# Gated cross attention: first k-step in column halves, W x gate weights behind the scores, batch 0 through DRAM

### Which function is being tuned?

```python
memory_proj = einsum('bme,de->bmd', memory, W_mem)
scores = einsum('bnd,bmd->bnm', hidden_states, memory_proj) / sqrt(D)
attn = softmax(scores)
memory_context = einsum('bnm,bmd->bnd', attn, memory_proj)
gate_input = concatenate([hidden_states, memory_context], axis=-1)
gate = sigmoid(einsum('bnf,df->bnd', gate_input, W_gate) + b_gate)
fused = hidden_states + gate * memory_context
return fused * rsqrt(mean(fused ** 2) + 1e-6) * norm_w
```

### What does the change do?

- The first k-step of x and of the upper gate weights (`wg1`) is loaded, split and multiplied in two halves of 256 columns, and right behind it stand the first k-step's gate products of tiles 2 and 3, which `gate_x` did before. `WARM_UP` goes from 10 to 7 products.
- ctxt of batch 0 is loaded ahead of `wg2`.
- Both `gate_weights` stand behind the scores and write the banks of `work[0]` and `work[1]`; they wait for the exponentials that read those banks.
- The remainders of `wg2` move from DVE to POOL; POOL makes the remainders of ctx of batch 0 after those of x of batch 1.
- The transposes on PE and the identity matrix are gone: all four tiles of batch 0 go through DRAM in two pairs, each stored and loaded before the next.

The diff, cut to its core:

```diff
-        wgm_bank = [gate[2], gate[3]]
+        wgm_bank = [work[0], work[1]]
...
-        WARM_UP = 10
+        WARM_UP = 7
...
-            for k in range(KD):
+            sp.dma_start(xt_raw[:, 0, FIRST], x_t[0, :, 0, FIRST]).then_inc(xt00_loaded, 16)
+            sp.dma_start(wm_raw[:, 0, :], w_mem[:, 0, :]).then_inc(wm_loaded[0], 16)
+            sp.dma_start(wgt_raw[:, 0, FIRST], w_gate_t[:, 0, FIRST]).then_inc(wg10_loaded, 16)
+            sp.dma_start(xt_raw[:, 0, SECOND], x_t[0, :, 0, SECOND]).then_inc(xt0_loaded[0], 16)
+            sp.dma_start(wgt_raw[:, 0, SECOND], w_gate_t[:, 0, SECOND]).then_inc(wg1_loaded[0], 16)
+            for k in range(1, KD):
                 sp.dma_start(xt_raw[:, k, :], x_t[0, :, k, :]).then_inc(xt0_loaded[k], 16)
                 sp.dma_start(wm_raw[:, k, :], w_mem[:, k, :]).then_inc(wm_loaded[k], 16)
                 sp.dma_start(wgt_raw[:, k, :], w_gate_t[:, k, :]).then_inc(wg1_loaded[k], 16)
+            load_ctxt(0)
             for i in range(2):
                 ks = slice(KD + 2 * i, KD + 2 * i + 2)
                 sp.dma_start(wgt_raw[:, ks, :], w_gate_t[:, ks, :]).then_inc(wg2_loaded[i], 16)
-            load_ctxt(0)
             load_ctx(0)
             load_xt(1)
             sp.dma_start(wmt_raw[:, :, :], w_mem_t).then_inc(wmt_loaded, 16)
             load_ctxt(1)
             load_ctx(1)
-            store_blocks(0, 0)
-            load_moved(0, 0)
+            for h in range(TN // PAIR):
+                store_blocks(0, h)
+                load_moved(0, h)
...
             remainders_of_ctxt(0)
-            remainders_of_ctx(0)
+            for k in range(KD):
+                pool.wait_ge(wg2_hi_done, k + 1)
+                remainder(wg2_lo[:, k, :], wgt_raw[:, KD + k, :], wg2_hi[:, k, :], wg2_ready, 1)
             pool.wait_ge(consts_done, 2)
             remainders_of_xt(1)
+            remainders_of_ctx(0)
             remainders_of_ctxt(1)
...
             ctxt_first_parts(0)
             for e in range(KE):
                 xw_first_part(0, e)
+            wg2_first_parts()
             ctx_first_parts(0)
-            wgm_first_part(0)
             for n in range(TN):
                 exponentials(0, n)
-            wgm_first_part(1)
+            for e in range(KE):
+                wgm_first_part(e)
             xt_first_parts(1, range(KD))
-            ctxt_first_parts(1)
+            for n in range(TN):
+                pt_first_part(0, n)
             act.wait_ge(wmt_loaded, 16)
             for e in range(KE):
                 nc.scalar.activation(wmt_hi[:, e, :], wmt_raw[:, e, :], ACT.Copy, scale=0.5)\
                     .then_inc(wmt_hi_done, 1)
-            for n in range(PAIR, TN):
-                pt_first_part_from_bank(n)
-            for n in range(PAIR):
-                pt_first_part(0, n)
+            ctxt_first_parts(1)
             for e in range(KE):
                 xw_first_part(1, e)
...
+            def first_xw(k, cols, start, x_hi, x_ready, count):
+                pe.wait_ge(x_hi, count)
+                for e in range(KE):
+                    es = slice(e * P, (e + 1) * P)
+                    nc.tensor.matmul(xw_bank[e][:, cols], wm_hi[:, k, es], xt_hi[:, 0, k, cols],
+                                     start=start, stop=False)
+                pe.wait_ge(wm_ready, k + 1)
+                for e in range(KE):
+                    es = slice(e * P, (e + 1) * P)
+                    nc.tensor.matmul(xw_bank[e][:, cols], wm_lo[:, k, es], xt_hi[:, 0, k, cols],
+                                     start=False, stop=False)
+                pe.wait_ge(x_ready, count)
+                for e in range(KE):
+                    es = slice(e * P, (e + 1) * P)
+                    last = nc.tensor.matmul(xw_bank[e][:, cols], wm_hi[:, k, es], xt_lo[:, 0, k, cols],
+                                            start=False, stop=k == KD - 1)
+                    if k == KD - 1:
+                        last.then_inc(xw_done, 1)
+
+            def first_gates(k, cols, start, w_hi, w_ready, count):
+                pe.wait_ge(w_hi, count)
+                for n in range(2):
+                    ns = slice(n * P, (n + 1) * P)
+                    nc.tensor.matmul(gate[n][:, cols], xt_hi[:, 0, k, ns], wg1_hi[:, k, cols],
+                                     start=start, stop=False)
+                for n in range(2):
+                    ns = slice(n * P, (n + 1) * P)
+                    nc.tensor.matmul(gate[n][:, cols], xt_lo[:, 0, k, ns], wg1_hi[:, k, cols],
+                                     start=False, stop=False)
+                pe.wait_ge(w_ready, count)
+                for n in range(2):
+                    ns = slice(n * P, (n + 1) * P)
+                    nc.tensor.matmul(gate[n][:, cols], xt_hi[:, 0, k, ns], wg1_lo[:, k, cols],
+                                     start=False, stop=False)
...
             def first_products():
...
+                pe.wait_ge(wm0_hi_done, 1)
+                first_xw(0, FIRST, True, xt00_hi_done, xt00_ready, 1)
+                first_gates(0, FIRST, True, wg10_hi_done, wg10_ready, 1)
+                first_xw(0, SECOND, False, xt_hi_done, xt_ready, 1)
+                first_gates(0, SECOND, False, wg1_hi_done, wg1_ready, 1)
+                for n in range(2, TN):
+                    ns = slice(n * P, (n + 1) * P)
+                    product(gate[n][:, :], xt_hi[:, 0, 0, ns], xt_lo[:, 0, 0, ns],
+                            wg1_hi[:, 0, :], wg1_lo[:, 0, :], True, False)
+                for k in range(1, KD):
+                    pe.wait_ge(wm_hi_done, k)
+                    first_xw(k, slice(0, N), False, xt_hi_done, xt_ready, k + 1)
+                    first_gates(k, slice(0, D), False, wg1_hi_done, wg1_ready, k + 1)
...
             def xw(b):
                 if b == 1:
-                    pe.wait_ge(exp_done, 2)
+                    pe.wait_ge(wgm_ready, KE)
                 else:
                     pe.wait_ge(v_done, TN * (b - 1))
                 for e in range(KE):
 
             def gate_x(b, n):
                 ns = slice(n * P, (n + 1) * P)
-                if b == 0:
-                    pe.wait_ge(wgm_ready, n - 1)
-                else:
+                if b > 0:
                     pe.wait_ge(z_done, TN * (b - 1) + n + 1)
-                for k in range(KD):
+                for k in range(1 if b == 0 else 0, KD):
                     last = product(gate[n][:, :], xt_hi[:, b % 2, k, ns], xt_lo[:, b % 2, k, ns],
...
             def gate_weights(e):
                 es = slice(e * P, (e + 1) * P)
+                pe.wait_ge(exp_done, e + 1)
                 for k in range(KD):
...
             first_products()
-            gate_weights(0)
             all_scores(0)
-            gate_weights(1)
+            for e in range(KE):
+                gate_weights(e)
             gate_x(0, 2)
             gate_x(0, 3)
-            pe.wait_ge(ident_done, 1)
-            for n in range(PAIR, TN):
-                transposes(0, n)
             xw(1)
             attend_ctx(0)
...
-            wgm_remainder(0)
             row_max(0, 0)
             row_max(0, 1)
             row_max(0, 2)
             normalise(0, 1)
             flip(0, 1)
             normalise(0, 2)
+            flip(0, 2)
+            wgm_remainder(0)
             normalise(0, 3)
+            flip(0, 3)
             wgm_remainder(1)
+            for n in range(TN):
+                pt_remainder(0, n)
             for e in range(KE):
                 dve.wait_ge(wmt_hi_done, e + 1)
                 nc.vector.scalar_tensor_tensor(out=wmt_lo[:, e, :], in0=wmt_raw[:, e, :], scalar=0.5,
                                                in1=wmt_hi[:, e, :].bitcast(F32), op0=ALU.mult,
                                                op1=ALU.subtract).then_inc(wmt_ready, 1)
-            for n in range(PAIR, TN):
-                pt_remainder_from_bank(n)
-            for n in range(PAIR):
-                pt_remainder(0, n)
             for e in range(KE):
                 xw_remainder(1, e)
```

More of the change, by code:

```diff
@@ L57, in bass_gated_cross_attention @@
     DVE_FUSED = TN - POOL_FUSED
+    FIRST, SECOND = slice(0, N // 2), slice(N // 2, N)
     LAST_POOL_FUSED = 2
@@ L112, in bass_gated_cross_attention @@
         eps = sb("eps", [P, 1])
-        ident = sb("ident", [P, P])
         warm = sb("warm", [P, 512], BF16)
@@ L130, in bass_gated_cross_attention @@
         xt0_loaded = [sem(f"xt0_loaded{k}") for k in range(KD)]
+        xt00_loaded = sem("xt00_loaded")
+        wg10_loaded = sem("wg10_loaded")
         wg1_loaded = [sem(f"wg1_loaded{k}") for k in range(KD)]
@@ L141, in bass_gated_cross_attention @@
         wm0_hi_done = sem("wm0_hi_done")
+        xt00_hi_done = sem("xt00_hi_done")
+        xt00_ready = sem("xt00_ready")
+        wg10_hi_done = sem("wg10_hi_done")
+        wg10_ready = sem("wg10_ready")
         wm_hi_done = sem("wm_hi_done")
@@ L166, in bass_gated_cross_attention @@
         prob_ready = sem("prob_ready")
```

(85 more changed lines are left out.)

### What did one profiled run look like?

How to read it: one execution, slowest core, us unless ns; L and a number is a source line. 1 busy time by engine, 2 the same in 40 slices (tenths; PEclk the granted TensorE clock), 3 DMA queues, 4 the chain that set the end, 5 groups by cost and what they waited for, 6 DMA issues and landing times.

```text
span 171.0 us, 2114 instructions
## 1 busy us (share of the span) xinstructions
PE 163.8 (96%) x738; PEld 133.9 (78%) x738; DVE 101.9 (60%) x175; ACT 77.7 (45%) x163; POOL 70.2 (41%) x79
## 2 busy tenths in 40 slices
PE   7999999999999999999999999999999999999960
PEld 2578888888888888888888888888888888888960
DVE  0568669493379967411389979012299888025792
ACT  3567856761591265415651476015160573113641
POOL 1000831990197296604930498505000593003831
PEclk9999999999999999999999999999999999999997
DMA  3999772589122796464303855340004666510041
GB/s 106 291 358 416 306 242 55 182 246 424 79 83 60 266 310 206 184 202 170 123 0 95 213 185 201 127 166 0 0 0 108 167 222 245 187 58 2 4 184 61
DMA packets 13643, 27.93 MB, mean 163 GB/s; under 512 B 1344, under 2 KB 5696, under 8 KB 13248
## 3 DMA queue, kind: packets, MB, share of 16 engines
q1 hardware_dynamic: 13488, 27.66, 48.3%
q10 hardware_dynamic: 144, 0.13, 0.2%
HBM read 19.92 MB, written 7.86 MB: 162 GB/s over the span
## 4 chain that ended last, share of the span: by engine, by line
PE 88%; DMA 2%; DVE 2%; POOL 2%; issue 2%; ACT 2%; POOLq 0%; DVEq 0%; ACTq 0%
PE work L547 15%; PE work L545 15%; PE work L546 15%; PE gate L547 12%; PE gate L545 12%; PE gate L546 12%; DMA xt_raw<-x_t_dram 2%; PE work L564 1%; PE work L569 1%; PE work L574 1%; PE gate L585 1%; PE gate L590 1%; PE gate L581 1%; DVE v L816 1%; POOL rstd L337 1%
## 5 line engine op out<-in xcount | busy, mean ns | idle before, releaser
L328 POOL TENSOR_TENSOR rows<-v,rows 128x512 f32<-128x512 f32 x11 | 14.2, 1294 | 43.0 <-DVE v L816 42.9
L547 PE MATMUL gate<-wg_hi,xt_lo 128*128 128x512 f32 (+1 forms) x60 | 22.5, 375 | 0.0
L546 PE MATMUL gate<-wg_lo,xt_hi 128*128 128x512 f32 (+1 forms) x60 | 22.5, 375 | 0.0
L545 PE MATMUL gate<-wg_hi,xt_hi 128*128 128x512 f32 (+1 forms) x60 | 22.5, 375 | 0.0
L765 DVE TENSOR_TENSOR ct_lo<-work,ct_hi 128x512 fp32r<-128x512 f32 x8 | 5.5, 691 | 27.4 <-ACT ct_hi L466 27.4
L310 POOL TENSOR_TENSOR ctxt_lo<-ctxt_raw,ctxt_hi 128x512 fp32r<-128x512 f32 x8 | 13.2, 1667 | 18.2 <-ACT ctxt_hi L402 18.2
L425 ACT ACTIVATE z<-z 128x512 f32<-128x512 f32 (+1 forms) x17 | 10.1, 602 | 20.8 <-DVE z L808 20.8
L310 POOL TENSOR_TENSOR ctx_lo<-ctx_raw,ctx_hi 128x512 fp32r<-128x512 f32 x8 | 10.2, 1289 | 22.9 <-ACT ctx_hi L411 22.9
L310 POOL TENSOR_TENSOR xt_lo<-xt_raw,xt_hi 128x512 fp32r<-128x512 f32 x12 | 16.0, 1367 | 6.6 <-ACT xt_hi L420 6.5
L466 ACT ACTIVATE ct_hi<-work 128x512 fp32r<-128x512 f32 x8 | 4.8, 598 | 29.8 <-PE work L547 29.8
L449 ACT ACTIVATE prob<-work,neg_max 128x512 f32<-128x512 f32 x16 | 10.9, 686 | 10.0 <-DVE neg_max L792 10.0
(11 more groups left out here) (95 smaller groups left out, 394.2 us busy)
## 6 DMA issues: line engine op xcount, KB each, us to landing
rows<-x_dram SPq DMA_DIRECT2D x4, 1024.0 KB, 5.9
out_dram<-rows SPq DMA_DIRECT2D x15, 256.0 KB, 2.1
blocks<-raw_then_blocks SPq DMA_DIRECT2D x28, 128.0 KB, 2.3
raw_then_blocks<-blocks SPq DMA_DIRECT2D x7, 512.0 KB, 3.9
xt_raw<-x_t_dram SPq DMA_DIRECT2D x3, 1024.0 KB, 7.2
ctxt_raw<-ctx_t_dram SPq DMA_DIRECT2D x4, 512.0 KB, 5.1
ctx_raw<-ctx_dram SPq DMA_DIRECT2D x4, 512.0 KB, 3.4
xt_raw<-x_t_dram SPq DMA_DIRECT2D x4, 256.0 KB, 5.4
```

What stands on the lines that cost most here:

```text
L328: nc.gpsimd.tensor_tensor(rows[:, n, cols], v[:, n % 2, cols], rows[:, n, cols], ALU.add)\
L545: nc.tensor.matmul(bank, w_hi, m_hi, start=start, stop=False)
L546: nc.tensor.matmul(bank, w_hi, m_lo, start=False, stop=False)
L547: return nc.tensor.matmul(bank, w_lo, m_hi, start=False, stop=stop)
```

### How fast was the old version?

| what | before |
|---|---|
| time, median of 3 | 172.85 us |
| time of the profiled execution | 172.8 us |
| its span | 171.0 us |
| PE busy | 163.8 us (96%) |
| DVE / ACT / POOL busy | 101.9 / 77.7 / 70.2 us |
| DMA | 27.93 MB, mean 163 GB/s |

### What happened to the run time?

Run time went up by 9.4%.

The changed kernel takes 188.83 us (median of 4 runs, 188.09 to 190.05), against 172.75 us before on the same chip: 1.0939 times as long, 95% interval 1.091 to 1.0968. That is 16.08 us more, and 0.43 us beyond the upper end of the range; of the four runs the traced one, at 188.09 us, is the only one inside it.

A forecast was written before the change was run, and what follows sets the result against it. TensorE, busy 96% of the span, was taken to bound the kernel. Attention products starting at 51.1 us instead of 39.67 add 11.4 us, the restart about 1.7, with nothing given back later: 186.0 us, range 183.6 to 188.4.

The forecast's parts named there:

- The direction and the wait: SP's queue: second ctx load waits for POOL's ctx remainders, probability stores stand behind it; slower, chance 0.95.
- from the stores to the load back 3.63, a second pair the same: Probabilities through DRAM: each of two pairs takes 3.63 us from stores to load back, with 0.4 between.
- The restart of TensorE: Attention products after TensorE's idle time of some 12 us: the slow restart costs about 1.7 us more.
- The start: First products on TensorE: begin perhaps 0.5 us earlier and end at about 17.5 us.
- The other side, 172.0 us without the blocked queue: Ctx remainders done before the flipped tiles: both round trips end near 39 us, under other products; kernel about 172.0 us.
- POOL ends the ctx remainders: POOL, after the next x remainders (5.48 us from 29.33): ctx remainders take 2.54 and end at 37.7 us.
- landing of the second load: Second pair's load back from DRAM: takes 3.4 us to land, ending the round trips at 49.2 us.
- splitting the last tiles: After the last load lands, ahead of the attention products: splitting adds some 1.9 us.
- attention products begin: Attention products of batch 0 on TensorE: start at 51.1 us, where they began at 39.67 before.
- shift of the end of these products: End of batch 0's attention products: 13.1 us later, from the later start (11.4) and slow restart (1.7).

### Why was the prediction right in its mechanism and short in its size?

The main cause of the slowdown is an order of waits across two engines. The second ctx load waits, in SP's one queue, until POOL has made the remainders of the first ctx. The change put those behind the remainders of the second x, which in turn wait for both W x gate products. So the load went out at 37.15 us instead of 22.85, and the stores of the probabilities, flipped by 25.56, stood behind it until 37.52. The attention products of batch 0 began at 53.15 us instead of 39.67. Three runs show it from both sides. With the load alone put behind the stores and their load back, the changed kernel took 173.76 us, so 15.07 of the 16.08 us went. With POOL's order alone put back it took 176.68 us. With POOL's order alone brought into the kernel before, where one pair goes through DRAM and not two, that one took 183.69 us, 10.94 more.

- **The direction and the wait: right.** The prediction found the load's wait in the old trace (remainders done at 22.83, load issued at 22.85) and followed it through the new order. POOL ended the ctx remainders at 37.12 us, forecast 37.7; the difference is mostly that four x remainders took 5.04 us, not 5.48.
- **The step that failed: "from the stores to the load back 3.63, a second pair the same".** The 3.63 was read from a pair that had the queue to itself: in the old trace the ctx load was issued 5.15 us ahead of it and landed after 3.4. After the change each pair had a 512 KB load right in front, and they took 4.81 and 5.02 us, together 2.57 more than the sum allowed. That is most of the 2.83 us between the 186.0 us forecast and the 188.83 measured; the other differences, listed below, roughly cancel. TensorE idled 14.8 us, where some 12 had been forecast. The mechanism stood in the prediction; this term of its sum was too small. With the ctx load taken from the front and the wait kept, the first pair took 3.59 us again and the second, behind the first pair's load back, 4.88.
- **The restart of TensorE: right.** 1.7 us were put down for it, and the attention products took 7.09 us instead of 5.45, 1.64 more. TensorE stood idle from 38.2 us; the granted clock was 1.00 up to 41 us, 0.50 (1.2 GHz) from 44 us on, and full again (2.4 GHz) from about 57 us. With 66 more products in the idle time it never fell, and the attention products took 5.55 us. That the size came out within 0.06 us is in part luck: with POOL's order alone in the kernel before they took 7.49 us, 2.04 more, and in the changed kernel with the load put behind but the wait kept 6.89 us, 1.44 more.
- **The start: sooner than forecast, with little effect.** First products half a microsecond earlier, ending at 17.5, was the forecast. They began at 3.92 instead of 5.49, 1.57 us earlier, and ended at 17.12 with six products more. The x products of batch 1 ended at about 38.2 us where those of the old kernel ended at 39.67, so the change did free 1.4 us on TensorE; nothing could use them.
- **The other side, 172.0 us without the blocked queue: too low.** The run with the load put behind took 173.76 us. Two pairs one after the other landed late enough that the attention products still waited 1.4 us, to 40.15. There the second pair through DRAM ended later than TensorE came to need it, and that wait is longer than the 0.80 us of the transposes that were taken away.

The sum, term by term:

| term | predicted | measured |
|---|---|---|
| POOL ends the ctx remainders | 37.7 | 37.12 |
| first pair, stores to load back | 3.63 | 4.81 |
| second pair | 3.63 | 5.02 |
| landing of the second load | 3.4 | 3.32 |
| splitting the last tiles | 1.9 | 2.10 |
| attention products begin | 51.1 | 53.15 |
| slow restart | 1.7 | 1.64 |
| shift of the end of these products | 13.1 | 60.24 - 45.12 = 15.12 |

The 1.9 us for the splitting had no row beside it; from ScalarE's start on the last tiles (51.05) to the first attention product (53.15) it took 2.10. Of the shift of 15.12 us the span shows 14.9.

Two smaller parts were in no term. The time outside the span is 188.09 - 185.9 = 2.19 us, against 172.8 - 171.0 = 1.8 before; the kernel with the load put behind has it too (173.41 - 171.3 = 2.11), the one with POOL's order alone has not (184.01 - 182.2 = 1.81). It came with the rest of the change and was not explained. And the median lies 0.74 us above the profiled execution, as the four executions differ by up to 1.96 us where those of the kernel before differ by 0.25; what differs among them stays open, as only one was traced.

The Trainium skill ("DMA: Bandwidth & Descriptors", section "Queues, rings and completion order") says that SP owns one ring on each of 16 DMA engines, and that each engine takes its descriptors in ring order. This case agrees: a first pair took 3.59 and 3.60 us with nothing right in front, 4.36 about 1 us behind a 512 KB load, and pairs right behind one took 4.81 to 5.02, but for 6.01 in one execution. The Trainium skill ("TensorE: Matmul & The Clock Gate", section "Part 1: The HAM clock gate") names two states of TensorE's clock, in which it gets all pulses or half of them. The granted clock here agrees: 1.00 before the wait, 0.50 in its later part, and values between only in stretches that hold a change.

### What carries over to other kernels?

When work is moved on one engine, list every wait that counts it, and look at what stands behind those waits in an in-order queue: a load that nobody needs yet can hold stores that everybody needs. Put into a queue first what can be issued first. When a transfer's length is read from a trace, read also what was in front of it, and price it with the neighbours that it will have; and before work is taken from a busy engine, see that what replaces it ends in time.

### What was not expected of the hardware?

- The clock can fall after the products have begun again. In the changed kernel with only POOL's order put back (176.68 us) TensorE idled for 3.3 us (38.4 to 41.74), the first five products started 0.23 to 0.31 us apart at a granted clock of 1.00, and only from 42.8 us was it 0.52 and then 0.50, until about 46 us, with the products 0.43 us apart. So a wait of 3.3 us cost some 1.6 us beyond itself: the attention products took 7.14 us. A wait of 1.4 us, in the changed kernel with the ctx load put behind (173.76 us), was followed by products at full rate, 5.53 us in all.
- POOL and DVE took longer side by side. While POOL made remainders, two remainders of probabilities on DVE took 3.14 us, and 1.29 when POOL was idle; POOL's two for ctx took 3.45 instead of the 2.54 in the changed kernel, where DVE was idle. The timeline of DVE and POOL in the changed kernel with the ctx load put behind, 33 to 41 us, shows both cases of the DVE remainders:

```profile
34.06 3.14 DVE L774 TENSOR_TENSOR pt_lo<-raw_then_blocks,pt_hi 128x512 fp32r<-128x512 f32 x2 [4.10 <-ACT pt_hi L470]
34.90 3.45 POOL L313 TENSOR_TENSOR ctx_lo<-ctx_raw,ctx_hi 128x512 fp32r<-128x512 f32 x2
...
38.71 1.29 DVE L774 TENSOR_TENSOR pt_lo<-raw_then_blocks,pt_hi 128x512 fp32r<-128x512 f32 x2 [1.51 <-ACT pt_hi L470]
```
